# Layer 0 of a graph network: summing normalised input rows first and projecting the sums, with the other projections inside the pass

## The diff under test

The first pass gathers rows of `n` itself from a new table `table_x`, so nothing has to be projected ahead of it. The rows are loaded and normalised while edges are sorted and nodes ordered; the own rows (in node order) are gathered and the weights turned during `slot_lists`. A class `Project0` normalises, turns and projects tile i+1 (own, v, q, k: 1024 columns) beside the features of tile i, at fixed steps `u` of the pass. `sage1_finish` multiplies the mean by `w1_l`, adds `own` and stores `relu` as the second table; it has one product. `layer0_join` multiplies [mean of h, h, mix] with [w2_l; w2_r; Wproj] in one product of six 128-row blocks.

```diff
 def sorted_edges(nc, s, c, g):
+        @block.scalar
+        def _(ac):
+            ac.dma_start(g.raw[:, 0:T - 1, :], g.x_in[0:(T - 1) * P, :].rearrange("(t p) f -> p t f", p=P)).then_inc(x_loaded, 16)
...
 def node_order(nc, s, c, g):      # DVE, after the meta scatter is released
+            for t in range(T):
+                v.bn_stats(bn[:, t, :], g.raw[:, t, :]).then_inc(measured, 1)
...
+            for t in range(T):
+                v.tensor_scalar(g.raw[:, t, :], g.raw[:, t, :], mv[:, t, 0:1], mv[:, t, 1:2], ALU.subtract, ALU.mult)
             ve.wait_ge(back_s, 16)
...
 def slot_lists(nc, s, c, g):
+            for t in range(T):        # POOL, after its windows
+                nc.gpsimd.indirect_dma_start(g.x[0:rows_n, t, :], None, g.x_in, ...c.nid...)
...
+            ac.dma_start(rows(g.table_x[0:T * P, :]), g.raw[:]).then_inc(tabled, 16)
...                                   # eight 128x256 weight blocks loaded and turned: PE, ACT
-def layer0_project(nc, s, c, g):
...
+class Project0:
+    def dve_first(self, ve, used):
...                                   # statistics of g.x, constants, then tile 0:
+        self.fill(ve, 0)
+        for u in range(5, 16, 2):
+            self.dve(ve, 0, 0, u, used)
+    def dve(self, ve, k, side, u, used):
+        if u == 1:
+            ve.wait_ge(self.turned, k)
+            self.fill(ve, k)
+        elif u == 5:
+            ve.wait_ge(self.product, k + 1)
+            v.tensor_tensor(tile(g.own, k), self.ps_a[:, 0:D], g.bias1[:], ALU.add).then_inc(self.own, 1)
...                                   # v1 (two sides) from ps_a
+        elif u == 7:
+            v.tensor_tensor(tile(g.qk, k), self.ps_b[:], g.bias_qkv[:, 0:2 * D], ALU.add).then_inc(self.added, 1)
+        elif u == 9:                  # square of q and k
...
+        elif u == 11:                 # sums by head, scale
...
+        elif u == 15:
+            ve.wait_ge(self.rooted, k + 1)
...                                   # max, reciprocal, times post, scale q and k
+    def pe_turn(self, pe, k):
+        pe.wait_ge(self.filled, k + 1)
...                                   # two transposes into ps_t
+    def pe_times(self, pe, k):
+        pe.wait_ge(self.copied, k + 1)
...
+        for to, col in ((self.ps_a, 0), (self.ps_b, 2 * D)):
+            for b in range(2):
+                last = self.nc.tensor.matmul(to[:], self.rowT[:, b * P:(b + 1) * P], self.g.wt0[:, b, col:col + 2 * D], start=(b == 0), stop=(b == 1))
+        last.then_inc(self.product, 1)
 def sage1_and_keys(nc, s, c, g):
         def pe_beside(pe, i, u, side):
+            if u == 0 and not last_one(i):
+                pe.wait_ge(pj.valued, i + 1)
+            if u == 2 and not last_one(i):
+                pj.pe_turn(pe, i + 1)
+            if u == 4 and not last_one(i):
+                pj.pe_times(pe, i + 1)
...
+            if u == 3 and not last_one(i):     # ACT
+                pj.act_copy(ac, i + 1)
+            if u == 13 and not last_one(i):
+                pj.act_root(ac, i + 1)
...                                   # DVE: steps with odd u
+            elif not last_one(i):
+                pj.dve(ve, i + 1, 1 - side, u, used)
...
-        sage(nc, s, c, "sage1", g.table_y, g.agg, g, dict(dve=dve_pre, pe=pe_pre, act=act_start),
+        sage(nc, s, c, "sage1", g.table_x, g.agg, g, dict(dve=dve_pre, pe=pe_pre, act=act_pre),
 def sage1_finish(nc, s, c, g):
-        project(nc, s, c, "p1", 2, wt, [(0, D), (D, D)], fill, take_dve, take_act, 1, store=(g.table_y, yout, pad, ()))
+            lk(v.tensor_tensor(tile(g.own, k), tile(g.own, k), bank(0)[:, 0:D], ALU.add))
+            return v.tensor_scalar(yout[:, slot, :], tile(g.own, k), 0.0, None, ALU.max)
+        project(nc, s, c, "p1", 2, wt, [(0, D)], fill, take_dve, None, 1, store=(g.table_y, yout, pad, ()))
 def layer0_join(nc, s, c, g):
+                nc.vector.tensor_tensor(g.x[:], g.x[:], bias[:, 0:1, :].to_broadcast([P, T, D]), ALU.add)
...
+            lk(v.tensor_scalar(row[:, 0:D], tile(g.agg, k), tile_col(g.inv_deg, k), None, ALU.mult))
+            lk(v.tensor_scalar(row[:, D:2 * D], tile(g.own, k), 0.0, None, ALU.max))
+            return v.tensor_copy(row[:, 2 * D:3 * D], tile(g.qk, k)[:, 0:D])
...
-        project(nc, s, c, "j0", 2, wt, [(0, D)], fill, take_dve, None, 2)
+            return nc.vector.tensor_tensor(tile(g.x, k), tile(g.x, k), bank(0)[:, 0:D], ALU.add)
+        project(nc, s, c, "j0", 6, wt, [(0, D)], fill, take_dve, None, 2)
```

More of the change, by code:

```diff
@@ L348, in slot_lists @@
         windows_i = sb("windows_i", [1, 1], I32)
+        raw_w = sb("raw_w", [P, 8, D])
+        tabled, w_loaded, w_turned, w_copied, own_got, blank = (
+            s("sl_" + w) for w in ("tabled", "w_loaded", "w_turned", "w_copied", "own_got", "blank"))
+        ps_w = x.enter_context(nc.psum_tensor("sl_ps_w", [P, 2, 512], F32))
+        jobs = [(m[r * P:(r + 1) * P, :], n * D + r * P) for n, m in enumerate(
+            (g.w1_r, g.w_qkv[2 * D:3 * D, :], g.w_qkv[0:D, :], g.w_qkv[D:2 * D, :])) for r in range(2)]
         win, val, keep = sb("win", [P, T, WIN], I32), sb("val", [P, T, WIN], I32), sb("keep", [P, T, WIN])
@@ L368, in _ @@
                                                  bass.IndirectOffsetOnAxis(ap=from_i[:, t:t + 1], axis=0)).then_inc(got, 16)
+            pool.wait_ge(blank, 1)
+            for t in range(T):
+                rows_n = P if t < T - 1 else TAIL
+                nc.gpsimd.indirect_dma_start(g.x[0:rows_n, t, :], None, g.x_in,
+                                             bass.IndirectOffsetOnAxis(ap=c.nid[0:rows_n, t:t + 1], axis=0)).then_inc(own_got, 16)
+            pool.wait_ge(own_got, 16 * T)
+        @block.scalar
+        def _(ac):
+            ac.dma_start(rows(g.table_x[0:T * P, :]), g.raw[:]).then_inc(tabled, 16)
+            ac.dma_start(g.table_x[ZROW:ZROW + 2, :], g.zero[0:2, :]).then_inc(tabled, 16)
+            for n, (m, _) in enumerate(jobs):
+                ac.dma_start(raw_w[:, n, :], m).then_inc(w_loaded, 16)
+            ac.dma_start(g.bias1[:], g.b1[None, :].to_broadcast([P, D])).then_inc(w_loaded, 16)
+            ac.dma_start(g.bias_qkv[:], g.b_qkv[None, :].to_broadcast([P, 3 * D])).then_inc(w_loaded, 16)
+            ac.dma_start(g.post[:, 0:H0], g.temperature[None, :].to_broadcast([P, H0])).then_inc(w_loaded, 16)
+            for n, (_, col) in enumerate(jobs):
+                ac.wait_ge(w_turned, n + 1)
+                nc.scalar.copy(g.wt0[:, :, col:col + P], ps_w[:, n % 2, 0:D].rearrange("p (b o) -> p b o", b=2)).then_inc(w_copied, 1)
+            ac.wait_ge(w_loaded, 16 * 11)
+            ac.wait_ge(tabled, 32)
         @block.tensor
@@ L382, in _ @@
                 nc.tensor.matmul(ps[3][:, 0:FLAT // GROUP], c.ones[0:T, :], past[:], start=True, stop=True).then_inc(pe_s, 1)
+            pe.wait_ge(w_loaded, 16 * 11)
+            for n in range(len(jobs)):
+                if n >= 2:
+                    pe.wait_ge(w_copied, n - 1)
+                for b in range(2):
+                    last = nc.tensor.transpose(ps_w[:, n % 2, b * P:(b + 1) * P], raw_w[:, n, b * P:(b + 1) * P], c.ident[:])
+                last.then_inc(w_turned, 1)
         @block.sync
@@ L471, in _ @@
         def _(sp):
-            for n, src, _, _ in jobs:
+            for n, src, *_ in jobs:
                 sp.dma_start(raw[:, n, :], src).then_inc(loaded, 16)
@@ L555, in take @@
                     ve.wait_ge(product, made(i, u))
-                    take_dve(i * UN + u, bank(u % 2), lk).then_inc(dve_done, 1)
+                    if store and not take_act:
+                        before, per = uses(u, 2, UN)
+                        ve.wait_ge(stored[u % 2], (i * per + before + 1) * 16)
+                        take_dve(i * UN + u, bank(u % 2), lk, u % 2).then_inc(dve_done, 1)
+                    else:
+                        take_dve(i * UN + u, bank(u % 2), lk).then_inc(dve_done, 1)
                 for u, slot in steps:
@@ L827, in body @@
             def body(i, q, t, first, ends=True):
-                extra = (lambda u: beside["dve"](ve, t, (q % 4) * 4 + u)) if t is not None else (lambda u: None)
+                extra = (lambda u: beside["dve"](ve, t, (q % 4) * 4 + u, q // 4)) if t is not None else (lambda u: None)
                 if q == 0:
@@ L836, in body @@
                 extra(0)
+                extra(1)
                 ve.wait_ge(paired, made(i, q))
@@ L839, in body @@
                 extra(2)
+                extra(3)
                 ve.wait_ge(halved, made(i, q))
@@ L856, in _, with features @@
             beside_loops(ac, lambda t, u, side: beside["act"](ac, t, u))
-def features(nc, s, c, name, g, column, x):
+def features(nc, s, c, name, g, column, x, scaled=None):
     wrapped, made, linear, used = s(name + "_wrapped"), s(name + "_features"), s(name + "_linear"), s(name + "_used")
@@ L895, in features, with __init__, fill, lk @@
     return feat, used, act_start, dve_start, wrap, lin, quad, ready
+class Project0:
```

(177 more changed lines are left out.)

38 lines of the change are left out of this document (31 added, 7 removed).

## What the kernel has to compute

```python
n = layernorm(x)
mean = lambda a: segment_sum(a[src], dst) / max(deg, 1)[:, None]
h = relu(mean(n) @ w1_l.T + n @ w1_r.T + b1)
sage = mean(h) @ w2_l.T + h @ w2_r.T + b2
q, k, v = split(n @ Wqkv.T + bqkv)        # 8 heads of 32
x = x + sage + mix(q, k, v) @ Wproj.T + bproj
# then: experts 0, a second layer (GAT, attention), experts 1
```

## Where the time went without the edit

| | |
|---|---|
| median of 3 runs | 4778.99 us (4769.42 to 4780.22) |
| profiled execution | 4776.16 us, span 4774.4 us |
| end of slot lists to first gather of the first pass | 251.8 to 510.7 us: PE busy 138.62 us, DVE 114.55 us, granted clock 0.76 |
| first pass | 510.7 to 1148.8 us: POOL 485.25 us, PE 409.47 us, DVE 298.86 us, clock 0.50 |
| finish and second projection | 1151.3 us to the first gather of the second pass at 1259.29 us |
| second pass | ends about 2005 us, clock 0.50 |
| join | 2005 to about 2097 us, clock 0.60 |

### Profiler output for the unedited kernel

How to read it: one execution, slowest core, us unless ns; L and a number is a source line. 1 busy time by engine, 2 the same in 40 slices (tenths; PEclk the granted TensorE clock), 3 DMA queues, 4 the chain that set the end, 5 groups by cost and what they waited for, 6 DMA issues and landing times. The chain is left out here.

```text
span 4774.4 us, 61367 instructions
## 1 busy us (share of the span) xinstructions
PE 2726.7 (57%) x12606; PEld 2312.9 (48%) x12606; DVE 2187.3 (46%) x8625; ACT 1069.5 (22%) x3843; POOL 2445.6 (51%) x2496
## 2 busy tenths in 40 slices
PE   0038577762799999251899335453434555543484
PEld 0014577751699999131798224343323333322473
DVE  4125554543343434352122446777546667772122
ACT  0001011100222222010111124344413444430131
POOL 2421577775566666504111147777627777732323
PEclk9569555555655555555899567655566777765797
DMA  7110333333222232301445222122214333320444
GB/s 189 8 55 20 73 100 100 98 101 74 64 84 83 79 81 81 82 0 50 147 144 186 69 39 56 45 55 52 45 36 99 98 99 97 99 52 27 126 139 133
DMA packets 251585, 389.80 MB, mean 82 GB/s; under 512 B 94521, under 2 KB 167064, under 8 KB 251414
## 3 DMA queue, kind: packets, MB, share of 16 engines
q0 software_dynamic: 106192, 275.13, 22.1%
q1 hardware_dynamic: 90298, 74.98, 5.3%
q10 hardware_dynamic: 54924, 38.11, 3.3%
HBM read 327.89 MB, written 60.12 MB: 81 GB/s over the span
## 5 line engine op out<-in xcount | busy, mean ns | idle before, releaser
L818 POOL DMA_INDIRECT sage_rows<-table_y,sage_idx x960 | 977.8, 1019 | 427.9 <-issue 283.9
L2021 PE MATMUL g_ps<-g_scaled,ident 128*128 128x132 f32 (+1 forms) x1920 | 592.3, 477 | 708.6 <-ACT g_scaled L2007 708.6
L2021 PEld LDWEIGHTS g_ps<-g_scaled,ident 128*128 128x128 f32 x1920 | 440.7, 283 | 875.2 <-ACT g_scaled L2007 600.6
L1931 POOL DMA_INDIRECT g_rows<-table_g,g_idx x480 | 516.3, 1076 | 184.3 <-issue 144.4
L1931 POOL DMA_INDIRECT g_rows<-table_l,g_idx x480 | 483.0, 1006 | 188.2 <-issue 140.5
L2007 ACT ACTIVATE g_scaled<-g_rows,g_weight 128x66 f32<-128x66 f32 (+1 forms) x1920 | 535.1, 361 | 0.8 <-PE g_ps L2021 0.7
L927 PE MATMUL kf_m<-v,kf_feat 128*128 (+2 forms) x2000 | 404.1, 382 | 122.7 <-DVE kf_feat L890 122.7
L927 PEld LDWEIGHTS kf_m<-v,kf_feat 128*128 128x128 f32 (+1 forms) x2000 | 392.5, 311 | 135.7 <-issue 129.8
L1001 PEld LDWEIGHTS qf_y<-mix,qf_featT 128*128 128x128 f32 (+1 forms) x2000 | 448.2, 333 | 0.0
L1001 PE MATMUL qf_y<-mix,qf_featT 128*128 128x33 f32 (+1 forms) x2000 | 435.2, 390 | 0.0
L1948 DVE CUSTOM_DVE_ANT_0 g_junk<-g_mix,g_att 128x67 f32<-128x67 f32 (+1 forms) x1920 | 388.9, 258 | 1.4 <-issue 1.0
(11 more groups left out here) (465 smaller groups left out, 3564.1 us busy)
## 6 DMA issues: line engine op xcount, KB each, us to landing
e_wi<-in_L_ffn_w_dram SPq DMA_DIRECT2D x52, 512.0 KB, 4.4
sage_rows<-table_y,sage_idx POOLq DMA_INDIRECT x960, 2.8
e_xin<-sorted ACTq DMA_DIRECT2D x116, 129.0 KB, 2.3
e_wo<-in_L_ffn_w_dram SPq DMA_DIRECT2D x26, 512.0 KB, 4.1
e_wi<-in_L_ffn_W_dram SPq DMA_DIRECT2D x17, 512.0 KB
e_wo<-in_L_ffn_W_dram SPq DMA_DIRECT2D x17, 512.0 KB, 3.9
sorted<-clear_zero ACTq DMA_DIRECT2D x1, 8448.0 KB
g_rows<-table_l,g_idx POOLq DMA_INDIRECT x480, 2.5
```

The lines of the kernel that those rows point to most:

```text
L818: nc.gpsimd.indirect_dma_start(rows_[:, q % SAGE_RING, u, :], None, table, bass.IndirectOffsetOnAxis(ap=idx[:, q // 4, k:k + 1], axis=0)). ...
L1931: nc.gpsimd.indirect_dma_start(rows_[:, q, u, :], None, table, bass.IndirectOffsetOnAxis(ap=idx[:, q // 4, k:k + 1], axis=0)).then_inc(gat ...
L2021: last = nc.tensor.matmul(ps[k % BANKS][:, 0:W], c.ident[:], scaled[:, k % 2, u, :], start=(u == 0), stop=(u == GROUP - 1))
```

## Forecast, written ahead of the run

GpSimd's gathers were taken to bound the first pass, behind a 259 us projection stage without gathers. 4779 - 240 + 50 - 25 + 65 + 10, less some rise of the clock, gave about 4630 us, range 4565 to 4710.

## Timing with the edit

The edit saved 3.0% of the run time.

The kernel takes 4632.33 us (median of 4 runs, 4625.79 to 4637.15) against 4779.6 us: a ratio of 0.9695, 95% interval 0.9676 to 0.9713. The profiled execution has a span of 4623.1 us, 151.3 us less than before.

The account below looks back on a forecast made before the run.

Parts of the forecast that it names:

- The stage ahead: Layer 0's projections before the first gather: the 259 us stage goes, 240 us saved net of about 35 us start, 20 hidden.
- The woven work: First pass: VectorE waits in order for the product, features come late; 23 us a tile against 21, 50 us given back.
- The finish: Second projection, after the first pass: it loses one of two products and saves some 25 us.
- The join: Joined product of layer 0: twelve weight passes where four stood, 5.5 to 6 us per tile against about 3, 65 us more.
- Early loads and contention: Loads moved ahead into the sorting and slot-list stages: 10 us more.
- The way to slower: Pass: turn, copy, product and VectorE's waits serialise at low clock, 32 us a tile, join 9: about 4830 us; slower 0.04.
- Some rise of the clock: TensorE's clock, place not named: some rise taken off the summed terms to reach about 4630 us.

## Looking back

### Why the prediction was right

The forecast was 4630 us; 4632 was measured. The main cause of the outcome is that the projections of layer 0 left a stage of their own, in which no row was gathered, and now run beside the gathers. With only that undone, the projections put back ahead of the pass and the rest of the change kept, the kernel took 4773 us, 0.3% under the 4785 us of the kernel before beside it, where the change gains 3.05%: about nine tenths of the net gain hang on the weave. The profiled stages of layer 0 say much the same, 123 of 142 us. The rest of the change (no neighbour product and store ahead, gathers and weight turning hidden in the slot lists, a dearer join) nearly cancels.

- *The stage ahead, 240 us gone net of the start of the pass.* Right. From the end of the slot lists to the first gather it fell from 258.9 to 4.6 us; GpSimd then stands 11.5 us for VectorE's statistics and first tile: 243 us net. From the slot lists to VectorE's first sum it took 32.0 us, where the forecast had 35.
- *The woven work, 50 us given back, at 23 us a tile against 21, because VectorE must wait in order for the product and its features come late.* Right in size; the mechanism is shown for 30 us of it. The pass grew by 60.2 us, 11.5 of them the start, so 49 us. A tile took 23.0 us on average, with 7 us of VectorE's wait in each. Taking the product one group later, with all work kept, brought a tile to 21.6 us and the pass from 698 to 668 us; leaving nearly all of the wide products out brought it to the same 668. So the order cost 30 us, and TensorE's added work itself nothing that lay on the path.
- *What that term had wrong inside.* It put the whole loss on TensorE and the wait. The 30 us that stay in either of these two kernels are the 12 us of start and a longer gather: 1045 to 1050 ns on average where VectorE does the projection's work, 1008 ns with the projections ahead of the pass; some 40 ns times 480 gathers is 19 us. That the wait and the longer gathers together came to the 50 us that the forecast gave to the wait alone is luck. This last split is read from rows, no run takes it apart.
- *The finish, 25 us less.* The direction is right, the size 17.6 us, and 10 to 13 us in the five other kernels with the same finish (97.5 to 100.5 us against 110.8). The term was mis-sized, as it reckoned with the product alone: with half of it gone the mean granted clock of the stage fell from 0.79 to 0.70 (0.59 with the projections ahead of the pass), a set of four passes took 2.07 us in some tiles and 1.13 us in others, and VectorE waited 14.1 us for earlier row stores. No run takes the two apart.
- *The join, 65 us more, 5.5 to 6 us a tile.* Right: 61.1 us, 5.3 us a tile. With the two terms of h left out of the join the tiles cost 59 instead of 132 us, so the six-block product is its cause, and only 17.6 us of that had been saved in the finish.
- *Early loads and contention, 10 us.* Right: 8.2 us, but not by the way named alone. Edge lists landed 10.2 us later behind the early load of x, 2.5 us more were lost up to the writing of the slot lists, and that writing took 4.5 us less (its copies follow each other every 1.36 us, before every 1.57), for a reason that no run shows. With the load held back the edges came at the old time, but later steps then took longer, and 2 of the 8 us came back.
- *The way to slower, everything serialising at the low clock.* It did not happen. The clock rose while the wide products ran: the eight passes of a tile took 5.6 us, between the 3.4 us that the forecast took from the old stage (four fifths of its 4.56 us would be 3.65) and twice that, and the features right behind them 1.09 us instead of 1.98. The mean granted clock of the pass went from 0.50 to 0.60, between the two levels of 1.2 and 2.4 GHz. The Trainium skill, "TensorE: Matmul & The Clock Gate", says in its part on the clock gate that the clock takes one of two values by how busy TensorE has been; the rows agree, passes of one shape take either of two durations.
- *Some rise of the clock, 9 us less.* Not shown. What the clock did inside layer 0 is in the terms above. The stages behind it, which the change does not touch, were 9.7 us shorter in the profiled execution at the same mean clock of 0.70, and in three other kernels with the same work there they took 2673 to 2693 us, around the 2677 of before. That the total came within 2 us of the forecast is in part luck.

The terms as measured, -243, +49, -18, +61 and +8, come to -143 us; the profiled executions differ by 151, of which 10 lie in stages that the change does not touch.

### What to carry to other kernels

Work woven beside a stage that another engine bounds is cheap if each step of it asks for its input only when that is due: an in-order engine that asks a group too early stops everything queued behind it, and moving that one wait gave 30 us here with no work taken away. It is not free: with the wait moved, the pass still took 668 us, where it took 636 us with the same projections in a stage of 176 us ahead of it. When a product is moved to another stage, price it there: the join grew by 61 us for blocks whose going saved 18 in the finish. An early load is not free either, as it competes with the small transfers that the first stage waits for.

### What the runs showed of the hardware that was not expected

GpSimd's gathers take longer beside VectorE's sums and products of two tiles. In the woven pass of the kernel after, from the timeline:

```profile
575.68 0.94 POOL L794 DMA_INDIRECT sage_rows<-table_x,sage_idx  x1 [0.30 <-issue]
...
584.82 1.49 POOL L794 DMA_INDIRECT sage_rows<-table_x,sage_idx  x1 [0.30 <-issue]
```

The first falls into VectorE's 7 us stand (572.7 to 579.8 us); the second runs beside products and sums of two tiles and a reduction on VectorE. In the whole pass 192 of the 480 gathers meet no VectorE sum or product whose two inputs both lie in SBUF: they take 0.946 us on average and none over 0.967, also the 30 that meet other VectorE work (statistics, or sums that read PSUM). The other 288 take 1.113 us on average. The mean over 480 gathers is 1008 ns with the projections ahead of the pass, 1046 ns with them woven in, 1050 with the product taken later as well, and 1045 with the wide products left out, so it does not go with TensorE's wide products. The Trainium skill, "SBUF — State Buffer", says under "Who interferes with whom" that VectorE and GpSimd share a pair of ports and that some VectorE instructions make a GpSimd instruction wait; the rows agree, with 0.94 against 1.49 us. No run takes those VectorE instructions away by themselves, so this is read from one trace.
